# A first half of 512 tokens run ahead through the norms and two experts, in an attention and mixture-of-experts kernel

**Profiler page.** The page is one execution under the profiler, slowest core; times in us unless marked ns, Lnnn a source line. Parts: engine busy times, 40 slices in busy tenths (PEclk is TensorE's granted clock), DMA queues, the critical chain, the costliest instruction groups (busy, mean ns, idle before and its releaser), DMA issues.

```text
span 164.4 us, 2689 instructions
## 1 busy us (share of the span) xinstructions
PE 152.3 (93%) x948; PEld 110.9 (67%) x948; DVE 120.4 (73%) x266; ACT 95.3 (58%) x131; POOL 35.3 (21%) x44
## 2 busy tenths in 40 slices
PE   7999699999899899889999899899899899999970
PEld 2467367676648667567888688688688688688850
DVE  1799965586888767965494975966957958958781
ACT  4053242243355788993868577677777768768600
POOL 7860003803044100000610500501402304100000
PEclk9999999999999999999999999999999999999998
DMA  4993000340000000000698140130120000000006
GB/s 127 231 225 106 2 0 4 125 134 0 0 2 6 0 0 0 0 4 8 251 482 359 56 128 4 14 113 0 50 77 0 0 0 0 0 0 0 4 2 128
DMA packets 11541, 10.86 MB, mean 66 GB/s; under 512 B 1749, under 2 KB 10242, under 8 KB 11274
## 3 DMA queue, kind: packets, MB, share of 16 engines
q1 hardware_dynamic: 10474, 10.19, 20.6%
q10 hardware_dynamic: 1056, 0.52, 1.2%
HBM read 10.15 MB, written 0.56 MB: 65 GB/s over the span
## 4 chain that ended last, share of the span: by engine, by line
PE 51%; DVE 26%; ACT 10%; issue 7%; DMA 3%; DVEq 1%; SPq 0%; ACTq 0%
DVE h_lo L860 10%; PE ps L1259 6%; PE ps L1261 5%; PE ps L1260 5%; PE ps L1087 5%; PE ps L999 4%; ACT h_hi L516 4%; PE ps L1182 4%; PE ps L1183 4%; PE ps L1184 4%; DMA comb_all<-in_x 3%; DVE part_all L912 2%; PE ps L1070 2%; ACT h_f L512 2%; PE ps L1148 2%
## 5 line engine op out<-in xcount | busy, mean ns | idle before, releaser
L860 DVE TENSOR_TENSOR h_lo<-h_f,h_hi 128x1024 fp32r<-128x1024 f32 x30 | 43.3, 1446 | 14.0 <-ACT h_hi L516 14.0
L512 ACT ACTIVATE h_f<-ps,b_now 128x1024 f32<-128x1024 f32 x30 | 33.6, 1120 | 22.7 <-PE ps L1184 17.4
L362 POOL TENSOR_TENSOR w_lo<-raw,w_hi 128x1024 fp32r<-128x1024 f32 x8 | 20.2, 2520 | 88.0 <-DVE w_hi L685 88.0
L516 ACT ACTIVATE h_hi<-ps,b_now 128x1024 fp32r<-128x1024 f32 x30 | 33.3, 1111 | 0.0
L1259 PE MATMUL ps<-h_hi,w_hi 128*128 128x512 f32 x64 | 26.1, 408 | 1.9 <-DVE h_lo L860 1.9
L1182 PE MATMUL ps<-n_hi,w_hi 128*128 128x512 f32 x64 | 25.5, 398 | 1.4 <-ACT h_hi L516 1.4
L1261 PE MATMUL ps<-h_lo,w_hi 128*128 128x512 f32 x64 | 25.3, 396 | 0.0
L1183 PE MATMUL ps<-n_hi,w_lo 128*128 128x512 f32 x64 | 25.2, 394 | 0.0
L1260 PE MATMUL ps<-h_hi,w_lo 128*128 128x512 f32 x64 | 25.2, 394 | 0.0
L1184 PE MATMUL ps<-n_lo,w_hi 128*128 128x512 f32 x64 | 24.9, 389 | 0.0
L1259 PEld LDWEIGHTS ps<-h_hi,w_hi 128*128 128x128 f32 x64 | 12.0, 188 | 6.9 <-DVE h_lo L860 4.1
(11 more groups left out here) (188 smaller groups left out, 202.1 us busy)
## 6 DMA issues: line engine op xcount, KB each, us to landing
raw<-in_L_ffn_w SPq DMA_DIRECT2D x16, 256.0 KB, 3.1
comb_all<-comb_dram SPq DMA_DIRECT2D x1, 3072.0 KB, 11.3
comb_all<-comb_dram SPq DMA_DIRECT2D x1, 1024.0 KB, 4.4
comb_all<-in_ctx ACTq DMA_DIRECT2D x2, 256.0 KB, 5.0
comb_all<-in_x SPq DMA_DIRECT2D x2, 256.0 KB, 4.2
x<-in_x SPq DMA_DIRECT2D x2, 256.0 KB, 5.4
out<-y SPq DMA_DIRECT2D x4, 128.0 KB, 2.5
onw<-n_L_xattn_outnorm_weight SPq DMA_DIRECT2D x1, 64.0 KB, 3.6
```

The source lines that it names most:

```text
L362: pool.tensor_tensor(w_lo[:, slot, :], raw[:, slot, :], w_hi[:, slot, :].bitcast(F32), ALU.subtract).then_inc(s["p_wlo"], 1)
L512: act.activation(h_f[:, g % 2, :], src, ACT.Silu, bias=bias)
L516: act.activation(h_hi[:, g % 4, :], src, ACT.Silu, bias=bias).then_inc(s["a_hi"], 1)
L860: dve.tensor_tensor(h_lo[:, g % 4, :], h_f[:, g % 2, :], h_hi[:, g % 4, :].bitcast(F32), ALU.subtract).then_inc(s["v_lo"], 1)
```

**Timings so far.**

| | before |
| --- | --- |
| median of 3 runs | 166.47 us (166.46 to 167.17) |
| the profiled execution | 166.42 us, span 164.4 us |
| TensorE busy | 152.3 us, 93% of the span |
| VectorE / ScalarE / GpSimd busy | 120.4 / 95.3 / 35.3 us |
| granted TensorE clock | 0.996 of full speed, mean |
| chain that ended last | PE 51%, DVE 26%, ACT 10%, issue 7%, DMA 3% |

**Computes.**

```python
x = x + mlstm_attention(layernorm(x), ctx, ctx)          # with a norm per head
# feed-forward, on layernorm(x):
res = x_in
n = layer_norm(x_in, g1, be1)
x = res + n + (n @ mix_w + mix_b)
res = x
n = layer_norm(x, g2, be2)
probs = softmax(n @ router_w)                             # 8 experts
topw, topi = top_k(probs, 2)
combine = sum(one_hot(topi) * topw)
h = silu(einsum('td,edf->tef', n, w1) + b1)               # 128 -> 512
y = einsum('tef,efd->ted', h, w2) + b2                    # 512 -> 128
out = res + einsum('te,ted->td', combine, y)
```

**Modification.** The first half (tiles 0 to 3) goes alone through the norms, then through all eight chunks of experts 0 and 1 in pieces of 512 tokens, each in one PSUM bank out of a ring of three. GpSimd makes the low parts of these pieces, and of the first four pieces of the second half. The second half's norms run between the pieces: their inverse square roots are made on VectorE alone, with an integer first guess. The routing's exponential stands on ScalarE behind the third piece of the second half, between two table loads. The combine weights are transposed half after half into one bank. The first weighing is done by halves, and the second chunk of expert 2 waits for it. The remaining experts run as before, their up banks exchanged. Blank lines of the diff are left out here, and "..." stands for parts left out.

```diff
-T_BANK, Z_BANK = (2, 7), (3, 3, 4, 5)
...
+T_BANK, Z_BANK = (2, 7), (3, 4, 5, 5)
+LAST = NX * FC - 1
+RING = (2, 0, 1)
+Y_BANK = ((3, 7), (4, 5))
...
-FILL_WARM, FILL_Q, FILL_GATES, FILL_A, FILL_SUMS, FILL_HEADS, FILL_NORMS, FILL_Z, FILL_ROUTE, FILL_UP = 30, 5, 7, 3, 4, 19, 1, 1, 4, 3
...
+FILL_WARM, FILL_Q, FILL_GATES, FILL_A, FILL_SUMS, FILL_HEADS, FILL_NORMS, FILL_MIX, FILL_STATS, FILL_Z, FILL_UP = 30, 5, 7, 3, 4, 4, 1, 2, 12, 1, 3
...
+            def low_piece(half, n):
+                cols = slice(512 * half, 512 * half + 512)
+                pool.wait_ge(s["a_hi"] if half else s["a_p"], n + 1)
+                if n >= 4:
+                    pool.wait_ge(s["t_down"] if half else s["t_pd"], n - 3)
+                pool.tensor_tensor(h_lo[:, n % 4, cols], h_f[:, n % 2, cols], h_hi[:, n % 4, cols].bitcast(F32),
+                                   ALU.subtract).then_inc(s["v_lo"] if half else s["p_lo"], 1)
+            for n in range(2 * FC):
+                low_piece(0, n)
+            for n in range(FC):
+                low_piece(1, n)
...
+            def piece(half, n):
+                cols = slice(512 * half, 512 * half + 512)
+                act.wait_ge(s["t_up"] if half else s["t_pu"], n + 1)
+                src, bias = ps[:, piece_bank(half, n), :], b1_now[:, n // FC, n % FC:n % FC + 1]
+                if n % FC == 0:
+                    act.wait_ge(s["v_b1"], n // FC + 1)
+                if n >= 2:
+                    act.wait_ge(s["v_lo"] if half else s["p_lo"], n - 1)
+                act.activation(h_f[:, n % 2, cols], src, ACT.Silu, bias=bias)
+                if n >= 4:
+                    act.wait_ge(s["t_down"] if half else s["t_pd"], n - 3)
+                act.activation(h_hi[:, n % 4, cols], src, ACT.Silu, bias=bias
+                               ).then_inc(s["a_hi"] if half else s["a_p"], 1)
...
             rsqrt_guess(3, 3, 8)
+            act.wait_ge(s["v_mr1"], 1)
+            centre(nrow, [x_mid[:, t] for t in (0, 1)], mr1[:, 0, 1], r1[:, 0, 1], 2, s["a_nrow"])
+            affine_t(0, n_t, G1_AT, s["t_nrow"], s["a_nt"])
             squares(1)
             rsqrt_guess(2, 4, 32)
-            act.wait_ge(s["v_mr1"], 1)
-            centre(nrow, [x_mid[:, t] for t in range(4)], mr1[:, 0, 1], r1[:, 0, 1], 4, s["a_nrow"])
-            affine_t(0, n_t, G1_AT, s["t_nrow"], s["a_nt"])
-            rsqrt_guess(4, 5, 8)
-            act.wait_ge(s["v_mr1"], 2)
-            centre(nrow[:, 4:8], [x_mid[:, t] for t in (4, 5)], mr1[:, 1, 1], r1[:, 1, 1], 2, s["a_nrow"])
-            affine_t(1, n_t, G1_AT, s["t_nrow"], s["a_nt"])
-            rsqrt_guess(5, 6, 4)
+            rsqrt_guess(5, 5, 4)
+            act.preload_act_table_set("silu_and_others")
             act.wait_ge(s["v_mr2"], 1)
-            centre(zn, [z_tile(t) for t in range(4)], mr2, r2, 4, s["a_zn"])
-            rsqrt_guess(6, 7, 4)
+            centre(zn, [z_tile(t) for t in (0, 1)], mr2, r2, 2, s["a_zn"])
+            affine_t(0, n2_hi, G2_AT, s["t_n2"], s["a_n2"])
             affine_t(0, n2, G2_AT, s["t_n2"], s["a_n2"])
-            act.wait_ge(s["v_mr2"], 2)
-            centre(zn[:, 4:8], [z_tile(t) for t in (4, 5)], mr2[:, 4:8], r2[:, 4:8], 2, s["a_zn"])
-            affine_t(0, n2_hi, G2_AT, s["t_n2"], s["a_n2"])
+            for n in range(2 * FC):
+                piece(0, n)
+                if n == 3:
+                    affine_t(1, n_t, G1_AT, s["t_nrow"], s["a_nt"])
             affine_t(1, n2, G2_AT, s["t_n2"], s["a_n2"])
             affine_t(1, n2_hi, G2_AT, s["t_n2"], s["a_n2"])
-            act.wait_ge(s["v_rt"], 2)
-            act.activation(rt[:, 1], rt[:, 0], ACT.Exp).then_inc(s["a_rexp"], 1)
-            act.preload_act_table_set("silu_and_others")
+            for n in range(2 * FC):
+                piece(1, n)
+                if n == 2:
+                    act.preload_act_table_set("exp_and_others")
+                    act.wait_ge(s["v_rt"], 2)
+                    act.activation(rt[:, 1], rt[:, 0], ACT.Exp).then_inc(s["a_rexp"], 1)
+                    act.preload_act_table_set("silu_and_others")
...
+            def rsqrt_here(u, n, dst):
+                bits, r0, h, t = rs_bits[:, u - 4 if u == 4 else 1, 0:n], rs_0[:, u, 0:n], rs_h[:, u, 0:n], rs_t[:, u, 0:n]
+                v, q = rs_in[:, u, 0:n], rs_q[:, u, 0:n]
+                k.wait()
+                k.mark(dve.tensor_scalar(bits, v.bitcast(mybir.dt.int32), 1, None, ALU.arith_shift_right))
+                k.then(dve.tensor_scalar(h, v, -27.0 / 1024, None, ALU.mult))
+                k.then(dve.tensor_scalar(r0.bitcast(mybir.dt.int32), bits, -1.0, float(0x5f3759df), ALU.mult, ALU.add))
+                k.then(dve.tensor_tensor(t, r0, r0, ALU.mult))
+                k.then(dve.tensor_tensor(t, t, v, ALU.mult))
+                k.then(dve.scalar_tensor_tensor(out=t, in0=t, scalar=-10.0 / 3, in1=t, op0=ALU.add, op1=ALU.mult))
+                k.then(dve.scalar_tensor_tensor(out=q, in0=t, scalar=5.0, in1=r0, op0=ALU.add, op1=ALU.mult))
+                k.then(dve.tensor_tensor(t, q, q, ALU.mult))
+                k.then(dve.tensor_tensor(t, t, h, ALU.mult))
+                k.then(dve.scalar_tensor_tensor(out=dst, in0=t, scalar=0.5625, in1=q, op0=ALU.add, op1=ALU.mult))
...
             heads_scale(0, 2)
+            heads_add(0)
             weigh(6)
+            norms_stats(0)
             weigh(7)
-            dve.wait_ge(s["p_xmid"], 1)
-            norms_stats(0, 3)
+            norms_out(0)
             heads_centre(1)
             heads_norm(1, 4)
-            norms_out(0, 3)
+            mixed_stats(0)
+            mixed_out(0)
             heads_scale(1, 4)
-            second_heads_add()
-            norms_stats(1, 5)
-            norms_out(1, 5)
-            mixed_stats(0, 6)
-            mixed_out(0, 6)
-            mixed_stats(1, 7)
-            mixed_out(1, 7)
+            heads_add(1)
             low_n2(0)
+            residual(0)
+            norms_stats(1)
+            norms_out(1)
+            second_norm()
+            mixed_stats(1)
+            mixed_out(1)
             residual(1)
-            def h_low(g_base, g):
-                n = g_base + g
-                dve.wait_ge(s["a_hi"], n + 1)
-                if not (isinstance(g_base, int) and n < 4):
-                    dve.wait_ge(s["t_down"], n - 3)
+            low_n2(1)
...
+            def weigh_first():
+                dve.wait_ge(s["t_down"], FC)
+                for half in range(2):
+                    cols = slice(512 * half, 512 * half + 512)
+                    dve.scalar_tensor_tensor(out=acc[:, cols], in0=ps[:, Y_BANK[0][half], :],
+                                             scalar=vecs_t[:, B2_AT:B2_AT + 1], in1=comb_all[:, 0, cols],
+                                             op0=ALU.add, op1=ALU.mult).then_inc(s["v_comb_e"], 1)
...
             for half in range(2):
                 dve.wait_ge(s["t_combt"], 4 * (half + 1))
-                dve.tensor_copy(comb_t[:, 512 * half:512 * half + 512], ps[0:NX, 4 + half, :]
-                                ).then_inc(s["v_combt"], 1)
-            h_low(0, 4)
+                dve.tensor_copy(comb_t[:, 512 * half:512 * half + 512], ps[0:NX, 6, :]).then_inc(s["v_combt"], 1)
+            def low_piece(n):
+                dve.wait_ge(s["a_hi"], n + 1)
+                dve.wait_ge(s["t_down"], n - 3)
+                dve.tensor_tensor(h_lo[:, n % 4, 512:TOK], h_f[:, n % 2, 512:TOK], h_hi[:, n % 4, 512:TOK].bitcast(F32),
+                                  ALU.subtract).then_inc(s["v_lo"], 1)
+            low_piece(FC)
             w_high(2, 0)
-            h_low(0, 5)
-            h_low(0, 6)
+            for n in range(FC + 1, 2 * FC):
+                low_piece(n)
             dve.wait_ge(s["comb_first"], 16)
-            weigh_y(0, 0, acc)
-            h_low(0, 7)
+            weigh_first()
...
+            keep_busy(FILL_MIX, 1)
             mix(0)
-            mix_bias(1)
-            pe.wait_ge(s["a_usq"], 4)
-            pe.wait_ge(s["v_ucw"], 4)
-            transpose_tiles(1, nrow, s["a_nrow"], s["v_nrow"], s["t_nrow"])
-            mix(1)
+            keep_busy(FILL_STATS, 1)
...
+            def piece_up(half, n):
+                if half == 0 and n % FC == 0:
+                    pe.wait_ge(s["v_whi"], n // FC + 1)
+                    pe.wait_ge(s["p_wlo"], n // FC + 1)
+                if half == 0 and n == 0:
+                    pe.wait_ge(s["v_n2lo"], 1)
+                elif half and n == 0:
+                    pe.wait_ge(s["v_n2lo"], 2)
+                m = 2 * FC * half + n
+                if m >= 3:
+                    if m - 3 < 2 * FC:
+                        pe.wait_ge(s["a_p"], m - 2)
+                    else:
+                        pe.wait_ge(s["a_hi"], m - 3 - 2 * FC + 1)
+                up_half(*w1_parts(n // FC, n % FC), piece_bank(half, n), half
+                        ).then_inc(s["t_up"] if half else s["t_pu"], 1)
...
+            def piece_down(half, n):
```

(147 more changed lines are left out.)

145 lines of the change are left out of this document (42 added, 103 removed).

**Effect.** Run time went up by 10.4%.

The changed kernel takes 184.83 us (median of 10 runs, 182.89 to 191.47) against 166.46 us in the same jobs. The ratio is 1.1043, with a 95% interval of 1.0991 to 1.1094; it compares fast runs alone, those within 1.5% of the fastest of their kernel, and so lies under the quotient of the medians, 1.110. The profiled execution took 186.21 us, span 183.9; its TensorE also ran at half clock for a while near 20 us, ahead of anything that the change moves, which puts all later times of this trace about 2.1 us late.

The account below looks back on a forecast made before the run. TensorE's expert matmuls and the serial chain bringing routing weights to the first weighing were taken to set the time: a 7.5 us deficit, less 1 to 2 given back, about +5.5, so 172.0 us, range 168.0 to 175.5.

Parts of the forecast that it names:

- The first expert matmul at 57, 4.7 us earlier: First half's start: norm factors near 43.5, mixed norm still waiting for second heads' squares and table load; matmul at 57.
- The moved work of some 6.8 us now stands on TensorE's path: Between the pieces: routers, second mix bias, transposes and mix, some 6.8 us on TensorE, where filler matmuls stood before.
- The second half's first piece 17.3 us behind the first half's: Second half's start on TensorE: 57 + 15 pieces x 0.70 + 6.8, about 74.3 us.
- The sum: Time of the second half's first piece: 57 + 15 pieces x 0.70 + 6.8, about 74.3 us.
- The routing weights late, and TensorE standing: Routing after the second half's first pieces: exponential done near 80.5, weights 84.5, transposed copies 87.4, weighing ends near 95.5.
- Where TensorE stands: TensorE's waits before expert 2's second chunk: about 3 us before the transposes, 1 at the next low part, 3 there.
- Later stalls give back 1 to 2 us: After expert 2's second chunk: of a 7.5 us deficit, later stalls caused by late weights return 1 to 2 us.
- The strongest way to the other side: First half's pieces start at 52, exponential reached 5 us sooner, stalls shrink, end at 165 us; chance of faster 0.12.
- the other part of that rival: Routing on ScalarE: the exponential is reached 5 us sooner, in the case that ends at 165 us.

**Why the direction was right and the size wrong.**

The forecast was 172.0 us, 5.5 us slower, with 175.5 as its upper end; the kernel takes 184.83 us against 166.46, 18 us slower. **The main cause is that TensorE, between the expert matmuls, now waits for chains of small operations on VectorE: the second half's norms, the routing weights, and low parts behind them; GpSimd holds several of these operations up, and the clock falls behind the two longest waits.** From the first expert matmul of 512 columns to the 103rd TensorE needs 46.7 us instead of 26.5, for a start only 2.2 us earlier in the trace. With the softmax and its table loads left out alone the kernel took 179.6 us; with one-input operations in the second half's inverse square roots and fillers that hold the clock it took 178.8; with the reductions and without the softmax, one run at a clock of 0.993 took 173.7, the others 178.0 to 179.2 at 0.962 to 0.978.

The 46.7 us are made of 102 matmuls at 0.233 us (23.8), about 7.3 us of other work (router, bias, transposes and mix of the second half, 6.4, which stood ahead of the first expert matmul before, and the weights' transposes, 0.9, which were here before too), and 15.6 us of waits and slow clock. In the kernel before the same sum is 23.8 + 0.9 + 1.8. Of the 15.6 us the trace names 10.6 as waits: 3.5 for the routing weights, 3.1 for low parts on VectorE, 2.5 for the second half's two norms, 1.2 for GpSimd's low parts and 0.3 for the first weighing.

Against the forecast the 103rd matmul comes 10.8 us late (106.3 against 95.5): 2.5 us are in the start, 5.2 in the step from the first half's first expert matmul to the second half's, and 3.0 in the step from there.

- **The first expert matmul at 57, 4.7 us earlier.** Right at full clock: it is at 57.4 and 58.0 us in the two variants of the kernel whose profile shows no dip of the clock ahead of it. In the profiled run it is at 59.5, with 2.1 us lost to such a dip, and in four other variants at 59.5 to 60.9.
- **The moved work of some 6.8 us now stands on TensorE's path.** Right. With VectorE's blocked operations gone, the step from the first half's first expert matmul to the second half's is 17.8 us, against 17.3 in the forecast. 10.5 of it are expert matmuls and 0.9 waits for low parts, which leaves 6.4 for the moved work.
- **The second half's first piece 17.3 us behind the first half's.** Wrong, and the largest miss: it was 22.5 us. The sum had nothing but TensorE's own work in it, as if the second half's norms were hidden behind the pieces (runs of 512 tokens). They are a chain of dependent small operations on VectorE, and GpSimd, which now makes the low parts of the pieces, holds them up: operations on 8 columns that take 0.17 us alone took 1.1 to 1.2 us when they began while a low part of 1.28 us ran. Exchanged for one-input reductions in the same number they took 0.16 to 0.18 us beside the same low parts, and the step became 17.8 us. With fillers that hold the clock in both kernels this is worth 3.1 us of the step (20.9 to 17.8) and 2.4 us of the time (178.8 and 180.8 us, by their ratios to the kernel before in the same job). Another 1.6 us of the miss is the clock: with fillers alone the step shrank from 22.5 to 20.9. The Trainium skill, page "SBUF — State Buffer", section "Who interferes with whom", says that VectorE and GpSimd share one pair of SBUF ports under an exclusive lock, that a VectorE instruction with two SBUF inputs contends for it with a GpSimd instruction that reads SBUF, and that a `tensor_reduce` never contends on trn2; the traces agree with both, at 1.2 us against 0.16. The same section counts a single-input `tensor_scalar` among those that can contend, and this too was seen: four such operations on 128 columns took 2.88 us beside a low part and 1.11 us without.
- **The routing weights late, and TensorE standing.** Right in kind. From the second half's first piece to the 103rd matmul the forecast had 21.2 us; it was 24.2, for 14.2 us of work. The exponential was done 6.6 us behind the piece's first matmul (forecast: 6.2), and softmax and selection took 5.0 us instead of 4, with one operation blocked by GpSimd for 1 us. The two transposed copies took 4.5 us instead of 2.9, with 3 us of TensorE at 0.56 of its clock between them. Leaving out the exponential, its table loads, the softmax and the selection took 5.1 us off this step.
- **Where TensorE stands.** Misplaced: 3 us were put down to expert 2's second chunk, which needs the bank of expert 0's output. It waited 0.3 us. Instead two low parts came late, for waits of 1.4 and 1.7 us, and both waits stayed when the softmax was left out. The first of these low parts stood behind the two copies of the weights in VectorE's order, while GpSimd was idle; the second started while GpSimd made the low part of an expert's weights (`w_lo`, 2.75 us) and took 2.67 us, where 0.67 is usual. This is read from the trace; no run changes the order or moves `w_lo`.
- **The clock.** Missing from the sum. Behind the waits the granted clock was 0.57 over 69 to 73 us and 0.56 over 94 to 97 us, near the lower of its two levels, 1.2 instead of 2.4 GHz. With nothing but filler matmuls put in the two longest waits the granted clock stayed at 1.00 there and the kernel took 180.8 us, 3.8 us less, of which its trace shows 2.6 in the two steps. The changed kernel's runs spread over 8.6 us, those of the kernel before over 2.1, and the time goes with the mean granted clock: 182.89 us at 0.986, 184.91 at 0.962, 191.47 at 0.918. Five of the seven profiles of the changed kernel and its variants also have a dip ahead of the first expert matmul, and that of the kernel before has none; no run tells why.
- **Later stalls give back 1 to 2 us.** Wrong. From the 103rd matmul to the end the kernel takes 77.6 us, against 76.1 before; TensorE's waits for low parts there are 2.7 us in all, against 1.9.
- **The strongest way to the other side**, an earlier start that would bring the end to 165 us, did not happen: the start is where it was forecast, to 1 us where the clock was whole. Moving the exponential ahead of two pieces, the other part of that rival, gave 180.2 against 180.8 us with fillers in both kernels, and the intervals overlap.

The unsettled part: with one-input reductions and without the softmax 18.7 us remain in the step from the second half's first expert matmul to the 103rd, for 14.2 us of work. The trace names the waits in it (0.6 us for a piece behind ScalarE and GpSimd, 3.1 for low parts; the rest, 0.8, is short gaps), but no run takes them away one by one. Nor does a run keep the changed order with the moved work taken out, so its 6.4 us are read from the traces.

**What to carry to other kernels.**

Before work is pulled forward, list what it leaves behind it: chains that were free beside a full TensorE become the path once the matmuls that covered them are spent, and the matmuls' total stays the same. Before GpSimd is given elementwise work over SBUF, look which VectorE chain runs at that time; in a chain of eight small two-input operations four lost nearly the length of a GpSimd operation each. Reductions, and operations that read PSUM, lost nothing here; one-input operations on 128 columns in SBUF did lose. In a kernel bound by TensorE, a forecast that adds new waits should price the slow clock behind them too, and hold it with fillers before the variant is judged.

**What the runs showed of the hardware that was not expected.**

- Small VectorE operations with two SBUF inputs end with the GpSimd operation that they meet: 0.17 us became 1.12 to 1.23 us, with low parts of 1.27 us. A larger one, a low part of 512 columns, took 2.67 us instead of 0.67 when it started inside GpSimd's `w_lo`, an operation of 2.75 us on 1024 columns. `tensor_reduce` over an axis of one element does not wait (0.16 us), and neither did the four `tensor_scalar` that read PSUM at 78.05, which took 1.37 us beside low parts, while two of them took 0.72 us at 54.66 with GpSimd idle.
- A table load between two functions costs 1.28 us and little else: loads at 87.09 and 88.66, exponential at 88.38, next Silu at 89.95, so 1.3 us for each. The Trainium skill, page "ScalarE: Activation LUTs", section "What ACT_TABLE_LOAD costs", gives about 1.28 us for the load, which agrees, and 1.38 us more for a drain, which is not seen between these instructions; here the measurement decides.
- The clock fell in some profiles at places that no experiment's edit touches: over 15 to 25 us in the changed kernel's (0.67) and that of the reductions with 14 fillers (0.69), and over 40 to 50 us in three others (0.70 with the one-input reductions, 0.73 with them and no softmax, 0.72 with the exponential first), where the rest had 1.00. The stretch of 15 to 25 us lies ahead of the change. In that of 40 to 50 us the changed kernels run 4 filler matmuls where the kernel before runs 19; whether that bears on it was not tried.
